# A fused layer on one Trainium2 core: transposes placed between products on TensorE

## The chip, the cores and the metric

The kernel runs on one core of a Trainium2 chip. Its time is the device time of one execution in microseconds (us); a TensorE product, a copy on ScalarE or VectorE, a GpSimd scatter and a DMA each show in the trace with a start and a duration.

## The reference

The input x is 8192 rows (16 x 512) of 256 numbers, all float32. Each row is layer-normalised to xn. The output is x plus two branches of xn:

- A state-space block: u = rmsnorm(xn); Bu = u B^T (64 states); a linear scan h_t = lam h_(t-1) + Bu_t along each sequence of 512 rows; y = h C^T + D_skip u; x1 = xn + y; z = rmsnorm(x1); ffn = (silu(z w1^T) * (z w3^T)) w2^T with 688 hidden columns; the block gives x1 + ffn.
- A mixture of 32 experts: the router picks for each row 8 of 32 experts (4 of 8 groups first) with weights; each expert computes (silu(r Wg) * (r Wu)) Wd with 128 hidden columns; a shared expert with 256 hidden columns is added.

## The kernel before, in words

Every engine runs its own program in the order in which it is written; programs meet only at semaphores (`wait_ge`, `then_inc`). There is no scheduler: the order in the text is the order on the engine.

**Groups.** The dense part goes by 16 groups of 512 rows. A group is `pe_group` on TensorE (L1517), `act_group` on ScalarE (L764) and `dve_group` on VectorE (L1277). It has 8 chunks s of 128 hidden columns: chunks 0 and 1 belong to the shared expert and read `xT`, chunks 2 to 7 to the feed-forward network and read `zT`; both are transposed rows, two halves c of 128 columns by 512 rows. Of a chunk `gu_product` (L1482) makes the gate and up products (2 x 2 matmuls of 512 columns, one PSUM bank each), ScalarE the silu (`gate_tile`), VectorE the product h (`h_tile`), and `down_product` (L1500) adds h times the down weights into banks 6 and 7, four matmuls of 256 columns. On TensorE the down product of chunk s - 1 follows the gate and up products of chunk s. The next group is prepared meanwhile: behind the gate and up products of chunk 1 `transpose_x` turns its eight 128 x 128 blocks of xn into banks 0 and 1 (ScalarE copies them to `xT`); behind the down product of chunk 6 `transpose_z` does the same with z. In the first group everything is one chunk later (`lag`). In the second half of the groups xn is made by VectorE at the start of the group before (`a1_norm`, L1166, from an x that SP has loaded again), and in the first half it lies ready.

**Stages.** After a start with layer norm and router, groups 0 to 7 run while GpSimd scatters the rows of the first 4096 tokens to their experts (256 scatters one after the other, L664). Then comes the expert stage: 272 pairs of 128-row tiles, sorted by expert. Groups 8 to 15 come last, beside the gathering of the experts' results.

**A pair of the expert stage.** On TensorE pair n is: `e_gu(n)` (L1590), the gate and up products of its two tiles; `r_transpose(n + 1)` (L1581), four 128 x 128 transposes of the next pair's rows into PSUM bank (n + 1) % 2; `e_down(n - 1)` (L1605), the down products of the pair before. Where both tiles have one expert (`one_expert`, 178 pairs) `e_gu` is 4 matmuls of 256 columns, otherwise (94 pairs) 8 of 128 columns. Each float32 matmul is two instructions in the trace, each transpose one. On ScalarE the loop is, in this order:

```
            for n in range(ALL):
                e_gate(n)
                if n + 1 < ALL:
                    rT_copy(n + 1)
                if n >= 1:
                    e_out(n - 1)
```

`e_gate(n)` (L820) waits for `egu_ready`, which the last matmul of `e_gu(n)` raises, and makes the silu. `rT_copy(n + 1)` (L815) waits for `rposed`, which the last of the four transposes raises, and copies the bank to `rT`; it raises `rT_ready`, for which `e_gu(n + 1)` waits. `e_out` (L832) scales a down product. VectorE copies the weights of pair n + 2 (L1346, after `egu_ready`), makes `eh` (L1354) and the other half of the scaling (L1365). SP loads the rows of pair m + 4 when pair m is transposed and its routing weights are copied (L513); the ring has four places.

Of the kernel before, what the change touches and what calls it, by code (L numbers as in the profile page):

```python
# [5 lines left out]
P = 128  # L6
# [9 lines left out]
DC = D // P  # L16
# [15 lines left out]
GT = 4  # L32
# [17 lines left out]
def build(nc, x, log_lambda, BT, CT, D_skip, ssm_w, ssm_w_col, ffn_w_col, w13T, w2T, gateT, gate_bias, wexp,  # L50
# [19 lines left out]
    RING = 4  # L70
# [23 lines left out]
    with ExitStack() as ctx:  # L94
# [267 lines left out]
        def lag(g):  # L362

            return 1 if g == 0 else 0
# [1042 lines left out]
        def _(pe):  # L1407
# [36 lines left out]
            def rank_product(half, b):  # L1444

                cols = sel.rearrange("p (t e) -> p e t", e=E)[:, b * E // 2:(b + 1) * E // 2, :]
                at_bank = 4 + 2 * b if half == 0 else 0
                mm(ps[:, at_bank, :], ones_bf[:, :], cols, start=True, stop=True)
                mm(ps[:, at_bank + 1, :], after[:, :], cols, start=True, stop=True).then_inc(ranks_ready, 1)

            def transpose_group(src, posed):
                for c in range(DC):
                    for t in range(GT):
                        last = tp(ps[:, c, t * P:(t + 1) * P], src[:, t, c * P:(c + 1) * P], ident[:, :])  # L1454
                last.then_inc(posed, 1)

            def transpose_x(n):
                if n > FIRST:
                    pe.wait_ge(xn_ready, n - FIRST)
                transpose_group(xn_of(n), xposed)  # L1460

            def transpose_z(n):
                pe.wait_ge(z_ready, n + 1)
                transpose_group(z, zposed)
# [14 lines left out]
                              start=True, stop=True)  # L1479
                last.then_inc(y_ready, 1)  # L1480

            def gu_product(g, s):  # L1482
                c0 = CH * g + s
                if c0 >= 2:
                    pe.wait_ge(h_made, c0 - 1)
                if s == CH - 1:
                    for c in range(DC):
                        last = mm(ps[0:UP_AT + REST, 2 + 2 * (s % 2), :], w13_last[:, c, :], zT[:, c, :],  # L1488
                                  start=c == 0, stop=c == DC - 1)
                else:  # L1490
                    src = xT if s < 2 else zT
                    w = shgu if s < 2 else w13
                    lo = P * (s if s < 2 else s - 2)
                    for u in range(2):
                        for c in range(DC):
                            last = mm(ps[:, 2 + 2 * (s % 2) + u, :], w[:, u, c, lo:lo + P], src[:, c, :],  # L1496
                                      start=c == 0, stop=c == DC - 1)
                last.then_inc(gu_ready, 1)

            def down_product(g, s):  # L1500

                c = CH * g + s
                pe.wait_ge(h_made, c + 1)
                if s == 0:
                    if g > 0:
                        pe.wait_ge(part_ready, g)
                    else:
                        pe.wait_ge(ranks_used, 2)
                        pe.wait_ge(down_loaded, 16 * DOWNS)
                for t in (0, 2, 1, 3):  # L1510
                    at_p = slice(0, P) if s < CH - 1 else rest_rows(t // 2)
                    w = shd[:, s, :] if s < 2 else w2[at_p, s - 2, :]
                    last = mm(ps[:, 6 + t // 2, (t % 2) * D:(t % 2 + 1) * D], h[c % HR][at_p, t * P:(t + 1) * P], w,  # L1513
                              start=s == 0 and t % 2 == 0, stop=s == CH - 1 and t % 2 == 1, skip_group_check=True)
                last.then_inc(down_done, 1)

            def pe_group(g, more):  # L1517
                for s in range(CH):
                    if g == 0 and s == 1:
                        pe.wait_ge(ranks_used, 1)  # L1520
                    if s == 2:
                        if g == 0:
                            transpose_z(0)
                            pe.wait_ge(w13_folded, 1)
                        pe.wait_ge(zT_ready, g + 1)
                        if g == FIRST:
                            pe.wait_ge(zT_reloaded, 16)
                    gu_product(g, s)
                    if more and s == 1 + lag(g):
                        pe.wait_ge(zT_ready, g + 1)  # L1530
                        transpose_x(g + 1)
                    if more and s == 2 + lag(g):
                        bu_product(g + 1)
                    if more and s == 4 + lag(g):
                        y_product(g + 1)
                    if g in (3, 4) and s == 6:
                        pe.wait_ge(sel_ready, 2)
                        pe.wait_ge(x1_ready, g + 2)
                        rank_product(1, g - 3)
                    if s >= 1:  # L1540
                        down_product(g, s - 1)
                if more:
                    if g in (3, 4):
                        pe.wait_ge(ranks_used, g)
                    transpose_z(g + 1)
                down_product(g, CH - 1)

            pe.wait_ge(consts_made, 1)
# [29 lines left out]
            def load_offsets(n):  # L1578
                pe.load(regs[n // 2 % 3], te_row[0:1, 2 * n:2 * n + 4])

            def r_transpose(n):  # L1581

                pe.wait_ge(rows_loaded[n % RING], 16 * (n // RING + 1))
                for s in range(2):
                    for c in range(DC):
                        j = 2 * c + s
                        last = tp(ps[:, n % 2, j * P:(j + 1) * P], rows[n % RING][:, s, c * P:(c + 1) * P], ident[:, :])  # L1587
                last.then_inc(rposed, 1)

            def e_gu(n):  # L1590

                pe.wait_ge(rT_ready, n + 1)
                pe.wait_ge(wgu_ready, n + 1)
                of_s = [(0, 2)] if one_expert(n) else [(0, 1), (1, 2)]
                for s, end in of_s:
                    for u in range(2):
                        for c in range(DC):
                            at_w = (2 * c + u) * INNER
                            last = mm(ps[:, 2 + n % 2, (2 * u + s) * P:(2 * u + end) * P],  # L1599
                                      wgu[n % 2][:, s, at_w:at_w + INNER],  # L1600
                                      rT[n % 2][:, (2 * c + s) * P:(2 * c + end) * P],
                                      start=c == 0, stop=c == DC - 1)
                last.then_inc(egu_ready, 1)

            def e_down(n):  # L1605

# [11 lines left out]

            pe.wait_ge(te_loaded, 16 * 2)
            pe.wait_ge(zT_ready, FIRST + 1)  # L1620
            r_transpose(0)
            pe.wait_ge(wexp_loaded, 16 * WEXP_LOADS)
            for n in range(ALL):
                if n % 2 == 0:
                    load_offsets(n)
                e_gu(n)
                if n + 1 < ALL:
                    r_transpose(n + 1)
                if n >= 1:
                    e_down(n - 1)  # L1630
            e_down(ALL - 1)
# [49 lines left out]
```

## Time and profile before

| | us |
|---|---|
| median of 3 runs | 1688.78 (1688.38 to 1689.52) |
| the profiled execution, its own time | 1687.59 |
| its span in the trace | 1685.8 |
| TensorE busy in the span | 1604.5 |
| GpSimd busy | 1048.3 |
| VectorE busy | 973.8 |
| ScalarE busy | 624.0 |
| expert stage, first product to the first of group 8 | 463.33 to 1320.70 |

All durations below come from the profiled execution. Its own time is its span and 1.8 us around it, and it is 1.2 us under the median of the runs. A busy TensorE is not a TensorE at its peak: matmuls overlap in the pipeline, so the distance between two starts is their cost, not the duration of one.

### The profile page before, as it was taken

How to read it: one execution, taken by the hardware profiler on the slowest of the kernel's cores; microseconds unless marked ns; L12 is line 12 of the kernel's file. 1: busy time of each engine (PE TensorE's matmuls, PEld its weight loads, DVE VectorE, ACT ScalarE, POOL GpSimd, SP SyncE). 2: the span in 40 equal slices, each digit the busy share in tenths (PEclk: the TensorE clock that was granted, in tenths of full speed). 3: DMA queues.
4: the chain of work that ended last, by engine and by line, in shares of the span. 5: the costliest groups of instructions: out<-in, count | busy, mean ns of one | idle time of the engine just before them, and what ended most of it. 6: DMA issues, size and time to landing. Idle time of an engine off the chain costs nothing.

```text
span 1685.8 us, 26594 instructions
## 1 busy us (share of the span) xinstructions
PE 1604.5 (95%) x8010; PEld 1174.7 (70%) x8010; DVE 973.8 (58%) x2829; ACT 624.0 (37%) x1299; POOL 1048.3 (62%) x1085
## 2 busy tenths in 40 slices
PE   5589999999799999999999999999999999999995
PEld 3445555555488888888999999888888555555553
DVE  7875553663344444445555677666666346666665
ACT  5522222222244444444444444444444222222220
POOL 4327777777777777772000776676664477777771
PEclk9699999999899999999999999999999999999998
DMA  5897434338789999997655999999998644444341
GB/s 182 302 338 249 145 143 142 124 132 309 296 289 295 298 292 298 292 300 225 179 179 177 279 298 280 297 293 295 292 290 275 197 124 126 131 116 119 113 116 50
DMA packets 262095, 374.11 MB, mean 222 GB/s; under 512 B 29858, under 2 KB 226498, under 8 KB 261700
## 3 DMA queue, kind: packets, MB, share of 16 engines
q1 hardware_dynamic: 204452, 220.28, 41.8%
q0 software_dynamic: 49152, 142.67, 25.6%
q10 hardware_dynamic: 8352, 9.47, 1.6%
q8 instruction: 67, 1.10, 0.3%
q14 instruction: 72, 0.59, 0.1%
HBM read 188.01 MB, written 184.29 MB: 221 GB/s over the span
## 4 chain that ended last, share of the span: by engine, by line
PE 69%; POOL 15%; DVE 8%; issue 5%; DMA 1%; ACT 1%; SPq 1%; DVEq 0%; POOLq 0%
PE ps L1599 30%; POOL sorted_rows L664 15%; PE ps L1615 14%; PE ps L1496 10%; PE ps L1587 7%; PE ps L1513 6%; DVE big L1250 1%; DVE bn L863 1%; PE ps L1488 1%; DMA big<-in_x 1%; PE ps L1454 1%; DVE xe L1250 1%; DMA parts<-arena 0%; PE ps L1478 0%; PE ps L1470 0%
## 5 line engine op out<-in xcount | busy, mean ns | idle before, releaser
L675 POOL DMA_INDIRECT xe<-results,slots x384 | 384.3, 1001 | 328.8 <-DMA results<-arena 181.1
L1599 PE MATMUL ps<-arena 128*128 128x128 f32 (+1 forms) x2928 | 545.1, 334 | 7.8 <-DVE arena L1346 7.1
L1599 PEld LDWEIGHTS ps<-arena 128*128 128x128 f32 x2928 | 431.9, 191 | 96.5 <-ACT arena L815 61.0
L1346 DVE COPY arena<-big 128x512 f32 x366 | 154.7, 444 | 327.4 <-PE ps L1599 292.4
L664 POOL DMA_INDIRECT sorted_rows<-big,slots x256 | 254.8, 995 | 107.0 <-issue 77.7
L664 POOL DMA_INDIRECT sorted_rows<-xe,slots x256 | 248.6, 971 | 78.0 <-issue 78.0
L1496 PE MATMUL ps<-arena,w 128*128 128x512 f32 x640 | 289.5, 595 | 1.2 <-issue 1.2
L1615 PE MATMUL ps<-big,arena 128*128 x1088 | 280.0, 380 | 0.3 <-DVE arena L1354 0.3
L761 ACT ACTIVATE arena<-ps 128x512 f32<-128x512 f32 (+1 forms) x128 | 76.3, 596 | 482.9 <-PE ps L1496 435.9
L820 ACT ACTIVATE arena<-ps 128x256 f32<-128x256 f32 x272 | 104.2, 383 | 366.3 <-PE ps L1599 366.3
L1225 DVE TENSOR_TENSOR arena<-arena,ps 128x512 f32<-128x512 f32 x112 | 76.9, 687 | 253.8 <-ACT arena L761 246.1
L1496 PEld LDWEIGHTS ps<-arena,w 128*128 128x128 f32 x640 | 122.1, 191 | 121.4 <-issue 117.4
L1615 PEld LDWEIGHTS ps<-big,arena 128*128 128x128 f32 x1088 | 185.6, 190 | 14.7 <-issue 0.7
L1513 PE MATMUL ps<-w,arena 128*128 128x256 f32 (+1 forms) x768 | 171.8, 388 | 0.0
L815 ACT ACTIVATE arena<-ps 128x512 f32<-128x512 f32 x272 | 162.4, 597 | 20.7 <-PE ps L1587 6.3
L1513 PEld LDWEIGHTS ps<-w,arena 128*128 128x128 f32 (+1 forms) x768 | 131.8, 191 | 54.3 <-issue 38.7
L1587 PE MATMUL ps<-ident,arena 128*128 128x128 f32 x1088 | 164.2, 274 | 4.7 <-DMA arena<-sorted_rows 4.7
L832 ACT ACTIVATE arena<-ps,wcol 128x256 f32<-128x256 f32 x272 | 128.7, 473 | 87.5 <-PE ps L1615 86.6
L1365 DVE TENSOR_SCALAR arena<-ps,wcol 128x256 f32<-128x256 f32 x272 | 131.2, 482 | 47.8 <-PE ps L1615 40.3
L675 POOL DMA_INDIRECT big<-results,slots x128 | 126.9, 992 | 39.0 <-issue 39.0
L1587 PEld LDWEIGHTS ps<-ident,arena 128*128 128x128 f32 x1088 | 133.8, 141 | 23.1 <-issue 5.2
L1496 PE MATMUL ps<-arena,shgu 128*128 128x512 f32 x256 | 115.3, 603 | 3.1 <-DVEq L959 2.2
(206 smaller groups left out, 1293.5 us busy)
## 6 DMA issues: line engine op xcount, KB each, us to landing
arena<-sorted_rows SPq DMA_DIRECT2D x272, 288.0 KB, 3.8
results<-arena SPq DMA_DIRECT2D x272, 256.0 KB, 3.9
big<-in_x SPq DMA_DIRECT2D x32, 512.0 KB, 5.2
sorted_rows<-big SPq DMA_DIRECT2D x1, 13536.0 KB, 62.8
sorted_rows<-big ACTq DMA_DIRECT2D x1, 9216.0 KB, 43.6
xe<-results,slots POOLq DMA_INDIRECT x384, 4.3
out<-xe SPq DMA_DIRECT2D x48, 128.0 KB, 4.7
big<-in_wexp SPq DMA_DIRECT2D x1, 5632.0 KB, 18.7
```

Of the source, the lines that this page charges most:

```text
L664: pool.indirect_dma_start(out=sorted_rows[0:(FIRST_HALF if half == 0 else NTILE) * P, :], out_offset=bass.IndirectOffsetOnAxis(ap=slots[:, ...
L675: pool.indirect_dma_start(out=gathered_at[place(i)][:, k, :], out_offset=None, in_=results[0:(FIRST_HALF if half == 0 else NTILE) * P, :], ...
L815: nc.scalar.activation(rT[n % 2], ps[:, n % 2, :], ACT.Copy).then_inc(rT_ready, 1)
L820: nc.scalar.activation(eg[n % 2], ps[:, 2 + n % 2, 0:2 * P].rearrange("p (s i) -> p s i", s=2), ACT.Silu).then_inc(eg_ready, 1)
L832: nc.scalar.activation(ey[n % RING][:, 0, :], ps[:, 4 + 2 * (n % 2), 0:D], ACT.Copy, scale=wcol[:, n % RING, 0:1]).then_inc(ey_act, 1)
L1346: last = nc.vector.tensor_copy(wgu[n % 2][:, s, :], big[:, ds(at_w, 4 * INNER)])
L1365: tsc(ey[n % RING][:, 1, :], ps[:, 5 + 2 * (n % 2), 0:D], wcol[:, n % RING, 1:2], None, ALU.mult).then_inc(ey_dve, 1)
L1496: last = mm(ps[:, 2 + 2 * (s % 2) + u, :], w[:, u, c, lo:lo + P], src[:, c, :], start=c == 0, stop=c == DC - 1)
L1513: last = mm(ps[:, 6 + t // 2, (t % 2) * D:(t % 2 + 1) * D], h[c % HR][at_p, t * P:(t + 1) * P], w, start=s == 0 and t % 2 == 0, stop=s == ...
L1587: last = tp(ps[:, n % 2, j * P:(j + 1) * P], rows[n % RING][:, s, c * P:(c + 1) * P], ident[:, :])
L1599: last = mm(ps[:, 2 + n % 2, (2 * u + s) * P:(2 * u + end) * P], wgu[n % 2][:, s, at_w:at_w + INNER], rT[n % 2][:, (2 * c + s) * P:(2 * c ...
L1615: last = mm(ps[:, 4 + 2 * (n % 2) + s, 0:D], eh[n % 2][:, s, :], big[:, ds(at_w + 2 * D, D)], start=True, stop=True)
```

## The change

On TensorE alone, transposes are put between other products; no other engine's program changes.

- Expert stage: the four transposes of pair n + 1 stand inside `e_gu(n)`: one after each matmul of a one-expert pair, one after every second matmul of a two-expert pair. `egu_ready` is still raised by the last matmul; the fourth transpose comes behind it and raises `rposed`. The wait for the rows of pair n + 1 (`rows_here`) now stands ahead of `e_gu(n)`.
- Groups, x: the eight transposes of the next group's xn stand inside the gate and up products of chunk 1 (chunk 2 in group 0), two after each matmul. The waits for `zT_ready` and `xn_ready` now stand ahead of that chunk's products; `gu_ready` is raised by the last product, ahead of the last two transposes.
- Groups, z: the eight transposes of the next group's z stand inside the down product of chunk 6, two after each matmul; the wait for `z_ready` (and in groups 3 and 4 for `ranks_used`) stands ahead of it.

```diff
--- before.py
+++ after.py
@@ -1448,15 +1448,23 @@
                 mm(ps[:, at_bank, :], ones_bf[:, :], cols, start=True, stop=True)
                 mm(ps[:, at_bank + 1, :], after[:, :], cols, start=True, stop=True).then_inc(ranks_ready, 1)
 
+            def transpose_two(src, posed, j):
+
+                for t in (2 * (j % 2), 2 * (j % 2) + 1):
+                    last = tp(ps[:, j // 2, t * P:(t + 1) * P], src[:, t, j // 2 * P:(j // 2 + 1) * P], ident[:, :])
+                if j == 3:
+                    last.then_inc(posed, 1)
+
             def transpose_group(src, posed):
-                for c in range(DC):
-                    for t in range(GT):
-                        last = tp(ps[:, c, t * P:(t + 1) * P], src[:, t, c * P:(c + 1) * P], ident[:, :])
-                last.then_inc(posed, 1)
-
-            def transpose_x(n):
+                for j in range(4):
+                    transpose_two(src, posed, j)
+
+            def xn_here(n):
                 if n > FIRST:
                     pe.wait_ge(xn_ready, n - FIRST)
+
+            def transpose_x(n):
+                xn_here(n)
                 transpose_group(xn_of(n), xposed)
 
             def transpose_z(n):
@@ -1479,7 +1487,7 @@
                               start=True, stop=True)
                 last.then_inc(y_ready, 1)
 
-            def gu_product(g, s):
+            def gu_product(g, s, x_between=False):
                 c0 = CH * g + s
                 if c0 >= 2:
                     pe.wait_ge(h_made, c0 - 1)
@@ -1495,9 +1503,14 @@
                         for c in range(DC):
                             last = mm(ps[:, 2 + 2 * (s % 2) + u, :], w[:, u, c, lo:lo + P], src[:, c, :],
                                       start=c == 0, stop=c == DC - 1)
-                last.then_inc(gu_ready, 1)
-
-            def down_product(g, s):
+                            if x_between:
+                                if (u, c) == (1, DC - 1):
+                                    last.then_inc(gu_ready, 1)
+                                transpose_two(xn_of(g + 1), xposed, DC * u + c)
+                if not x_between:
+                    last.then_inc(gu_ready, 1)
+
+            def down_product(g, s, z_between=False):
 
                 c = CH * g + s
                 pe.wait_ge(h_made, c + 1)
@@ -1512,7 +1525,10 @@
                     w = shd[:, s, :] if s < 2 else w2[at_p, s - 2, :]
                     last = mm(ps[:, 6 + t // 2, (t % 2) * D:(t % 2 + 1) * D], h[c % HR][at_p, t * P:(t + 1) * P], w,
                               start=s == 0 and t % 2 == 0, stop=s == CH - 1 and t % 2 == 1, skip_group_check=True)
-                last.then_inc(down_done, 1)
+                    if t == 3:
+                        last.then_inc(down_done, 1)
+                    if z_between:
+                        transpose_two(z, zposed, (0, 2, 1, 3).index(t))
 
             def pe_group(g, more):
                 for s in range(CH):
@@ -1525,10 +1541,11 @@
                         pe.wait_ge(zT_ready, g + 1)
                         if g == FIRST:
                             pe.wait_ge(zT_reloaded, 16)
-                    gu_product(g, s)
-                    if more and s == 1 + lag(g):
+                    x_between = more and s == 1 + lag(g)
+                    if x_between:
                         pe.wait_ge(zT_ready, g + 1)
-                        transpose_x(g + 1)
+                        xn_here(g + 1)
+                    gu_product(g, s, x_between)
                     if more and s == 2 + lag(g):
                         bu_product(g + 1)
                     if more and s == 4 + lag(g):
@@ -1537,12 +1554,13 @@
                         pe.wait_ge(sel_ready, 2)
                         pe.wait_ge(x1_ready, g + 2)
                         rank_product(1, g - 3)
+                    z_between = more and s == CH - 1
+                    if z_between:
+                        pe.wait_ge(z_ready, g + 2)
+                        if g in (3, 4):
+                            pe.wait_ge(ranks_used, g)
                     if s >= 1:
-                        down_product(g, s - 1)
-                if more:
-                    if g in (3, 4):
-                        pe.wait_ge(ranks_used, g)
-                    transpose_z(g + 1)
+                        down_product(g, s - 1, z_between)
                 down_product(g, CH - 1)
 
             pe.wait_ge(consts_made, 1)
@@ -1578,20 +1596,25 @@
             def load_offsets(n):
                 pe.load(regs[n // 2 % 3], te_row[0:1, 2 * n:2 * n + 4])
 
-            def r_transpose(n):
+            def r_transpose(n, j):
+
+                s, c = j % 2, j // 2
+                last = tp(ps[:, n % 2, j * P:(j + 1) * P], rows[n % RING][:, s, c * P:(c + 1) * P], ident[:, :])
+                if j == 3:
+                    last.then_inc(rposed, 1)
+
+            def rows_here(n):
 
                 pe.wait_ge(rows_loaded[n % RING], 16 * (n // RING + 1))
-                for s in range(2):
-                    for c in range(DC):
-                        j = 2 * c + s
-                        last = tp(ps[:, n % 2, j * P:(j + 1) * P], rows[n % RING][:, s, c * P:(c + 1) * P], ident[:, :])
-                last.then_inc(rposed, 1)
 
             def e_gu(n):
 
                 pe.wait_ge(rT_ready, n + 1)
                 pe.wait_ge(wgu_ready, n + 1)
+                if n + 1 < ALL:
+                    rows_here(n + 1)
                 of_s = [(0, 2)] if one_expert(n) else [(0, 1), (1, 2)]
+                done = 0
                 for s, end in of_s:
                     for u in range(2):
                         for c in range(DC):
@@ -1600,7 +1623,11 @@
                                       wgu[n % 2][:, s, at_w:at_w + INNER],
                                       rT[n % 2][:, (2 * c + s) * P:(2 * c + end) * P],
                                       start=c == 0, stop=c == DC - 1)
-                last.then_inc(egu_ready, 1)
+                            done += 1
+                            if done == 4 * len(of_s):
+                                last.then_inc(egu_ready, 1)
+                            if n + 1 < ALL and done % len(of_s) == 0:
+                                r_transpose(n + 1, done // len(of_s) - 1)
 
             def e_down(n):
 
@@ -1618,14 +1645,14 @@
 
             pe.wait_ge(te_loaded, 16 * 2)
             pe.wait_ge(zT_ready, FIRST + 1)
-            r_transpose(0)
+            rows_here(0)
+            for j in range(4):
+                r_transpose(0, j)
             pe.wait_ge(wexp_loaded, 16 * WEXP_LOADS)
             for n in range(ALL):
                 if n % 2 == 0:
                     load_offsets(n)
                 e_gu(n)
-                if n + 1 < ALL:
-                    r_transpose(n + 1)
                 if n >= 1:
                     e_down(n - 1)
             e_down(ALL - 1)
```

## Rows read from the trace of the kernel before

**Rows 1.** Page, part 1: busy us (share of span), instructions, each engine.

```profile
PE 1604.5 (95%) x8010; PEld 1174.7 (70%) x8010; DVE 973.8 (58%) x2829; ACT 624.0 (37%) x1299; POOL 1048.3 (62%) x1085
```

**Rows 2.** Page, part 4: shares of the chain that ended last.

```profile
PE 69%; POOL 15%; DVE 8%; issue 5%; DMA 1%; ACT 1%; SPq 1%; DVEq 0%; POOLq 0%
```

**Rows 3.** Chain of waits around 450 us: start, us, what.

```profile
452.05 8.28 DMA parts<-arena
...
463.33 3.75 PE ps L1599 x8
```

**Rows 4.** Windows: length; busy PE, PEld, DVE, ACT, POOL; clock, DMA, GB/s.

```profile
463.00:468.00 5.00, 4.60 (x12) 3.41 (x12) 1.60 (x8) 0.41 (x2) 3.78 (x5) 0.51 0.89 318
...
465.00:1320.00 855.00, 853.92 (x5097) 732.97 (x5096) 485.63 (x1578) 394.32 (x815) 494.75 (x499) 1.00 0.86 269
```

**Rows 5.** Timeline of PE, one-expert pair: start, us, engine, line, operation.

```profile
599.54 1.98 PE L1599 MATMUL ps<-arena 128*128 128x256 f32 x8
601.36 0.60 PE L1587 MATMUL ps<-ident,arena 128*128 128x128 f32 x4
601.79 1.03 PE L1615 MATMUL ps<-big,arena 128*128 x4
602.66 1.98 PE L1599 MATMUL ps<-arena 128*128 128x256 f32 x8
```

**Rows 6.** Timeline of ACT, the same pair.

```profile
601.56 0.38 ACT L820 ACTIVATE arena<-ps 128x256 f32<-128x256 f32 x1 [1.29 <-PE ps L1599]
601.99 0.60 ACT L815 ACTIVATE arena<-ps 128x512 f32<-128x512 f32 x1
```

**Rows 7.** Timeline of ACT, a two-expert pair.

```profile
1004.85 0.38 ACT L820 ACTIVATE arena<-ps 128x256 f32<-128x256 f32 x1 [1.35 <-PE ps L1599]
1005.29 0.60 ACT L815 ACTIVATE arena<-ps 128x512 f32<-128x512 f32 x1
```

**Rows 8.** Waits, 465 to 1320 us: us in total, times, longest.

```profile
PEld ps L1599 <- ACT arena L815: 61.0, 271, 1.1
```

**Rows 9.** Timeline of ACT in group 7: silu, then a waiting instruction.

```profile
438.24 0.60 ACT L761 ACTIVATE arena<-ps 128x512 f32<-128x512 f32 x1 [5.83 <-PE ps L1496]
438.74 0.41 ACT L743 ACTIVATE arena<-arena 128x256 f32<-128x256 f32 x1
```

**Rows 10.** Groups by line and form, weight loads: busy us, mean ns, idle before.

```profile
L1599 PEld LDWEIGHTS ps<-arena 128*128 128x128 f32 x2928 | 431.9, 191 | 96.5 <-ACT arena L815 61.0 <-issue 7.5
...
L1587 PEld LDWEIGHTS ps<-ident,arena 128*128 128x128 f32 x1088 | 133.8, 141 | 23.1 <-issue 5.2
...
L1470 PEld LDWEIGHTS ps<-arena,bT 128*64 128x64 f32 x128 | 8.0, 141 | 14.3 <-issue 12.1
```

**Rows 11.** Page, part 6: DMA issues, KB each, us to landing.

```profile
arena<-sorted_rows SPq DMA_DIRECT2D x272, 288.0 KB, 3.8
```

**Rows 12.** Timeline of PE in group 8.

```profile
1320.70 7.11 PE L1496 MATMUL ps<-arena,shgu 128*128 128x512 f32 x16 [0.83 <-DVE arena L1365]
1328.95 1.06 PE L1454 MATMUL ps<-ident,big 128*128 128x128 f32 x8 [1.14 <-DVE big L873]
```

**Rows 13.** Timeline of DVE in group 8: xn of group 9.

```profile
1327.29 1.51 DVE L873 TENSOR_SCALAR big<-big,rstd,nmr 128x256 f32<-128x256 f32 x4 [6.84 <-DMA big<-in_x]
```

**Rows 14.** Timeline of PE in group 10.

```profile
1409.36 7.13 PE L1496 MATMUL ps<-arena,shgu 128*128 128x512 f32 x16
```

**Rows 15.** Timeline of DVE in group 10: xn of group 11.

```profile
1411.65 1.38 DVE L873 TENSOR_SCALAR big<-big,rstd,nmr 128x256 f32<-128x256 f32 x4 [0.15 <-DVE big L1237]
```

**Rows 16.** Timeline of DVE, the last of z for group 11.

```profile
1448.76 0.34 DVE L1213 TENSOR_SCALAR arena<-arena,rz 128x256 f32<-128x256 f32 x1
```

**Rows 17.** Timeline of PE, down product of chunk 6, group 10.

```profile
1449.59 1.89 PE L1513 MATMUL ps<-w,arena 128*128 128x256 f32 x8
```

**Rows 18.** Timeline of PE, group 0: the transposes of z.

```profile
140.02 1.83 PE L1454 MATMUL ps<-ident,arena 128*128 128x128 f32 x8 [3.04 <-DVE arena L1213]
```

**Rows 19.** Timeline of PE between group 7 and the first pair.

```profile
455.14 1.09 PE L1587 MATMUL ps<-ident,arena 128*128 128x128 f32 x4 [4.66 <-DMA arena<-sorted_rows]
```

## The prediction, made before the changed kernel ran

> **What bounds the kernel now.** I read the busy times first, then the chain that ended last, then the waits of the expert stage, and last the start times inside one pair. TensorE (PE) is busy 95% of the span [rows 1] and holds 69% of the chain [rows 2]; the reader is to see that nothing else comes near, and that the rest of the chain is GpSimd (POOL, 15%). POOL's part lies in the first half: its scatters run one after the other, and behind the last of them a store of 8.28 us ends at 460.33, after which the first pair starts at 463.33 [rows 3]. From there to 1320 us PE is busy 853.92 of 855 us at a granted clock of 1.00, which is the level of 2.4 GHz [rows 4].
>
> That busy share hides a wait. In a one-expert pair the starts are 599.54 (products), 601.36 (four transposes), 601.79 (four down passes of 256 columns), 602.66 (the next pair's products) [rows 5]: a period of 3.12 us. A down pass costs (602.66 - 601.79) / 4 = 0.216, a transpose (601.79 - 601.36) / 4 = 0.109. The eight product passes have 256 columns too and should take 8 x 0.216 = 1.73; they take 1.82. The 0.09 is the start: the first weight load waited for ScalarE's copy L815, as it does 271 times [rows 8]. On ScalarE the silu of the pair, L820, runs from 601.56 to 601.94, the copy of the transposed rows, L815, from 601.99 to 602.59 [rows 6]; the two-expert pair has the same picture, 1004.85 to 1005.23 and 1005.29 to 1005.89 [rows 7]. So ScalarE's two steps end just as PE runs out of work. Before the change two things release the copy at almost the same time: the last transpose (0.05 behind the end of the silu) and the silu itself, which stands ahead of the copy in ScalarE's program.
>
> **The change in a pair.** What it removes: the four transposes between the last product and the down passes. What it adds: three of them ahead of the last product, the fourth behind it. The number of instructions on PE is the same.
>
> The chain from pair to pair is now: last product pass, silu, copy, next pair's first load. Its parts:
> - Three transposes now stand ahead of the last product: 3 x 0.109 = +0.327. At the borders of the run of four (products into transposes, transposes into down passes) the distances in rows 5 leave no room for a cost of changing over, so I add none. No row shows a transpose alone between two products, so I bound it: from 0 (hidden altogether) to 0.109; that 0.109 is also what a transpose costs just ahead of a down pass, so I take it.
> - The copy no longer waits for the last transpose; it follows the silu. Back to back, ScalarE starts the next instruction before the one before has ended: L743, which also has a wait, starts at 438.74, and the silu ahead of it ends at 438.84 [rows 9], so 0.10 earlier. Today the copy starts 0.05 (one-expert) to 0.06 (two-expert) after the silu's end. It moves up by 0.05 + 0.10 = 0.15 relative to the silu. The other bound is that nothing overlaps here: it moves up by 0 to 0.05.
> - All else in the chain keeps its length: pass to silu (601.36 - 0.216 to 601.56: 0.42), silu 0.38, copy 0.60, copy to the first pass 0.16 (602.59 to 602.66 + 0.09).
>
> So a pair grows by 0.327 - 0.155 = 0.17 us, in both kinds of pair, since both terms are the same in both. Check on the whole of a one-expert pair: last pass starts after 7 x 0.216 + 0.327 = 1.84; silu from 2.26 to 2.64; copy from 2.54 to 3.14; next pair at 3.30 to the accuracy of these rows, against 3.12. PE's own work is 1.73 + 0.44 + 0.87 = 3.04, so PE now stands idle for about a quarter of a microsecond per pair where it stood 0.09. What is late is no longer the transposes but the silu ahead of the copy: the transposes are ready early and nobody may use them. The last pair has no transposes ahead of it: 271 x 0.17 = **+46.1 us**.
>
> What else moves in a pair. `egu_ready` comes 0.33 later; VectorE's weight copies of pair n + 2 and `eh` hang on it, both needed a pair later, with over 2 us to spare. The wait for the rows of pair n + 1 moves ahead of `e_gu(n)`, 1.8 us earlier. The loads are issued four pairs ahead and land after 3.8 us [rows 11]; even three periods of 3.12 are 9.4, so nothing. Queued behind that wait on PE are `e_gu(n)` and `e_down(n - 1)`, so a late load would cost its lateness in full.
>
> **The change in the groups.** The sixteen transposes of a group are moved, not added, and by the 0.109 above a place between products costs them nothing more. `gu_ready` of chunk 1 comes six transposes later (0.65), and its consumer has more than a chunk of room. What counts is the waits that move ahead.
> - Group 8, x: `xn_ready` is raised when L873 ends, at 1328.80, because its x comes late [rows 13]. Now PE does both shared products first (1320.70 plus 16 passes, 6.9 us) and then waits 1.14 for the transposes at 1328.95 [rows 12]. Afterwards the second product, half of those 6.9, waits too, starts at 1328.95 and lies behind the wait instead of ahead of it: **+3.4**. PE stands still for 4.7 us instead of 1.1. After a stop of 7.11 us before 463.33 the granted clock was 0.51 (1.2 GHz) and eight passes took 3.75 instead of 1.82 [rows 3 to 5], so I add **+1.9**; the bounds are 0 and that.
> - Groups 10 to 14, x: L873 ends at 1413.03 [rows 15], the second product starts at 1409.36 + 3.5 = 1412.9 [rows 14]. It would now wait for xn and start about 0.15 after it: +0.3, five times, **+1.5**. Group 9 has its xn earlier.
> - z: z is ready at 1449.10 [rows 16], the down product of chunk 6 starts at 1449.59 [rows 17]. The wait moves to this point and is met by then: 0. If VectorE came 0.5 later, it would cost the difference.
> - First half: group 0 waits 3.04 for z before its transposes [rows 18]; the down product of chunk 6 (1.7) will now stand behind that wait, with the clock low for a while. But at the end of the half PE waits 4.66 us for the first scattered rows [rows 19] and again until 463.33, and that end is set by POOL, so all of it is hidden: 0, at most a microsecond if group 0 loses more than this cover.
>
> **Sum.** 46.1 + 3.4 + 1.9 + 1.5 = 52.9. On the profiled execution's 1687.6 that is 1740.5; it lies 1.2 under the median of the runs, so 1741.7 against 1688.8.
>
> **Rivals.**
> 1. *Transposes between products cost next to nothing.* Place: the three ahead of the last product. For it: a transpose's weight load is 0.141 long, a product's 0.191; the load of 64 columns is 0.141 too [rows 10], so a transpose's load is about 0.05 shorter, and its 0.109 might be set by the next load rather than by its own streaming. Against: ahead of a down pass, whose load is a full one, it costs 0.109 as well. It decides at 0.052: three transposes at 0.155 / 3 leave the period as it is. At half of 0.109 the pairs gain or lose nothing (3 x 0.055 - 0.155 = 0.01, 3 us) and the groups' 6.8 stay: 1698. At 0 the pairs fall by 0.155: -42, with the groups 1653.6. Chance 0.08 (0.05 of it below the time of before).
>    The Trainium skill, "TensorE: Matmul & The Clock Gate", Part 2, says that PE pulls weight loads ahead of matmuls in flight; if that reached across a lone transpose, its 128 columns at 2.4 GHz would be an estimated 0.053 us and the pairs would stay about as they are. No row here shows it.
> 2. *The wait at the head of a pair goes.* The transposes are ready earlier, so the copy comes earlier and the 0.09 goes 271 times: -24, with the groups 1671. For it: the wait is there, and the copy ends it [rows 8]. Against: the copy can't pass the silu in ScalarE's program, and the silu waits for the last product. Chance 0.02.
> 3. *The clock falls.* PE gets a gap of about 0.25 us in each pair. For it: after long stops the clock was 0.51 [rows 4]. Against: gaps of 0.09 in each pair left it at 1.00. If one pair in ten ran at half speed, whose work of 3.04 becomes 6.08, that is 27 x 2.8 = 76 on top: 1818. Chance 0.05.
>
> **How the numbers follow.** The forecast case has 0.85: 1741.7, with its own range from 1725 (the lone transpose at 0.09) to 1760 (the copy gains only 0.08). The 8-in-10 range reaches down to part of rival 1 and up to the full lack of overlap (271 x 0.155 = 42 would be 1784, which I take only in part): 1712 to 1772. About 0.2% (3 us) is what a measurement of this kernel can tell from no change. Faster: rival 1 at its low end and rival 2, 0.07. The same: 0.02. Slower: 0.91.
>
> **What would show it.** Right: in the changed trace the one-expert period is 3.29 and the other 0.17 longer than now, L815 starts 0.10 before the end of L820, the first load of a pair waits some 0.4 us for L815 (0.22 now, 61.0 / 271), and a lone transpose costs 0.109. Group 8 stands still until 1328.95 plus the shift. Wrong: a period of 3.12 or less, a copy that starts before the silu, transposes that add less than 0.05, or a granted clock under 1.00 between the first and the last pair.

## The result, and the profile after

The changed kernel takes 1741.12 us (median of 4 runs, 1740.14 to 1744.72) against 1688.58 for the kernel before: a ratio of 1.0314 (95% interval 1.0296 to 1.0332), slower. The forecast was 1741.7. The profiled execution has a span of 1738.4 us, 52.6 more than before.

The busy times and the chain of the changed kernel's page, to be held against [rows 1, 2]:

```profile
PE 1654.6 (95%) x8010; PEld 1145.7 (66%) x8010; DVE 963.8 (55%) x2829; ACT 593.9 (34%) x1299; POOL 1067.4 (61%) x1085
...
PE 70%; POOL 15%; DVE 7%; issue 5%; DMA 2%; SPq 1%; ACT 1%; DVEq 0%; POOLq 0%
```

Nothing in them shows what went wrong. PE is busy 95% as before, with the same 8010 instructions, and its busy time has grown by 50 us without any work being added. A pass is drawn 0.38 us long while the next starts 0.22 after it, so most of a short stall lies under the drawn end of the pass before it. The loss shows in the start times. The timeline of PE over one one-expert pair of the changed kernel (start, us, engine, line; L1622 are the gate and up products, L1602 the transposes, L1642 the down products), to be held against [rows 5]:

```profile
610.11 0.70 PE L1622 MATMUL ps<-arena 128*128 128x256 f32 x2
610.64 0.27 PE L1602 MATMUL ps<-ident,arena 128*128 128x128 f32 x1
610.75 0.60 PE L1622 MATMUL ps<-arena 128*128 128x256 f32 x2
611.19 0.27 PE L1602 MATMUL ps<-ident,arena 128*128 128x128 f32 x1
...
612.38 1.03 PE L1642 MATMUL ps<-big,arena 128*128 x4
613.40 0.70 PE L1622 MATMUL ps<-arena 128*128 128x256 f32 x2
```

The pair's period is 613.40 - 610.11 = 3.29 us, where it was 3.12. A lone transpose takes 610.75 - 610.64 = 0.11, as much as one of the four in a row did. Four down passes cost 0.87, but the next pair's products start 1.02 after the first of them, 0.15 late, and their first pass takes 0.10 longer than the later ones (0.70 for two passes against 0.60): together the stall of a quarter of a microsecond. ScalarE in the same pair, to be held against [rows 6], and in a two-expert pair, to be held against [rows 7]:

```profile
612.47 0.38 ACT L820 ACTIVATE arena<-ps 128x256 f32<-128x256 f32 x1 [1.79 <-PE ps L1622]
612.75 0.59 ACT L815 ACTIVATE arena<-ps 128x512 f32<-128x512 f32 x1
...
1004.12 0.38 ACT L820 ACTIVATE arena<-ps 128x256 f32<-128x256 f32 x1 [1.85 <-PE ps L1622]
1004.40 0.59 ACT L815 ACTIVATE arena<-ps 128x512 f32<-128x512 f32 x1
```

The silu ends at 612.85, and the copy has started 0.10 before that, at 612.75; the two-expert pair has the same 0.10. No idle time stands before the copy: it has waited for nothing but its place in the program. Over the whole stage, how long the weight loads (PEld) waited for the copy (us in total, times, longest), to be held against [rows 8], and the stage's window (length; busy of PE, PEld, DVE, ACT, POOL; clock, DMA, GB/s), to be held against [rows 4]:

```profile
PEld ps L1622 <- ACT arena L815: 105.7, 270, 1.2
```

```profile
465.00:1364.00 899.00, 898.15 (x5091) 707.14 (x5091) 475.00 (x1575) 364.74 (x813) 511.17 (x499) 1.00 0.83 256
```

The first weight load of a pair now waits 105.7 / 270 = 0.39 us for the copy; it was 0.23. The granted clock stayed at 1.00, its upper level of 2.4 GHz, over this stage with that gap in every pair. The first product of group 8 comes 46.2 us later (1366.93 instead of 1320.70); the first pair began 0.2 later (463.57 instead of 463.33), so the stage itself has grown by 46.0.

Group 8 of the changed kernel, PE and VectorE, to be held against [rows 12, 13] (L1504 are the groups' gate and up products, L1526 the down products):

```profile
1366.93 3.67 PE L1504 MATMUL ps<-arena,shgu 128*128 128x512 f32 x8 [0.83 <-DVE arena L1365]
1374.92 1.86 PE L1504 MATMUL ps<-arena,shgu 128*128 128x512 f32 x2 [4.32 <-issue]
...
1381.00 1.89 PE L1526 MATMUL ps<-shd,arena 128*128 128x256 f32 x8
```

```profile
1373.44 1.38 DVE L873 TENSOR_SCALAR big<-big,rstd,nmr 128x256 f32<-128x256 f32 x4 [6.76 <-DMA big<-in_x]
```

The second product starts 0.10 after L873 has ended (1374.82); the profile names no releaser for it ("issue"), but `xn_here` stands right ahead of it. From its start to the down product it takes 6.08. The window from 1374 to 1380 has a clock of 0.72:

```profile
1374.00:1380.00 6.00, 5.08 (x13) 2.39 (x14) 1.41 (x4) 0.00 (x0) 4.48 (x6) 0.72 1.09 328
```

### The profile page after: what moved, and what is told of

It reads as the page before. It is cut to its first block, busy times and chain, and to the rows that moved or that the text cites. A ratio compares the mean times of both kernels' runs of the same rounds, so it can differ in the third digit from the quotient of the medians.

```text
span 1738.4 us, 26615 instructions
## 1 busy us (share of the span) xinstructions
PE 1654.6 (95%) x8010; PEld 1145.7 (66%) x8010; DVE 963.8 (55%) x2829; ACT 593.9 (34%) x1299; POOL 1067.4 (61%) x1085
## 4 chain that ended last, share of the span: by engine, by line
PE 70%; POOL 15%; DVE 7%; issue 5%; DMA 2%; SPq 1%; ACT 1%; DVEq 0%; POOLq 0%
PE ps L1622 31%; POOL sorted_rows L664 15%; PE ps L1642 14%; PE ps L1504 10%; PE ps L1602 7%; PE ps L1526 5%; DVE big L1250 1%; DMA big<-in_x 1%; DVE bn L863 1%; PE ps L1496 1%; PE ps L1454 1%; DVE xe L1250 1%; DMA parts<-arena 0%; PE ps L1486 0%; PE ps L1478 0%
## 5 line engine op out<-in xcount | busy, mean ns | idle before, releaser
L1622 PE MATMUL ps<-arena 128*128 128x128 f32 (+1 forms) x2928 | 639.6, 336 | 7.9 <-DVE arena L1346 7.0
L675 POOL DMA_INDIRECT xe<-results,slots x384 | 392.5, 1022 | 358.4 <-DMA results<-arena 200.0
L1622 PEld LDWEIGHTS ps<-arena 128*128 128x128 f32 x2928 | 412.5, 191 | 154.0 <-ACT arena L815 105.7
L664 POOL DMA_INDIRECT sorted_rows<-xe,slots x256 | 257.8, 1007 | 78.0 <-issue 78.0
L1602 PE MATMUL ps<-ident,arena 128*128 128x128 f32 x1088 | 297.0, 274 | 3.5 <-DMA arena<-sorted_rows 3.5
L1504 PE MATMUL ps<-arena,w 128*128 128x512 f32 x640 | 288.3, 592 | 1.4 <-ACT arena L752 1.4
L1642 PE MATMUL ps<-big,arena 128*128 x1088 | 280.0, 380 | 0.3 <-DVE arena L1354 0.3
L1642 PEld LDWEIGHTS ps<-big,arena 128*128 128x128 f32 x1088 | 185.6, 190 | 28.0 <-issue 0.7
L1504 PEld LDWEIGHTS ps<-arena,w 128*128 128x128 f32 x640 | 121.3, 190 | 119.0 <-issue 114.9
L1526 PE MATMUL ps<-w,arena 128*128 128x256 f32 (+1 forms) x768 | 179.9, 387 | 5.4 <-DVE arena L1213 4.7
L1602 PEld LDWEIGHTS ps<-ident,arena 128*128 128x128 f32 x1088 | 154.3, 142 | 22.3 <-issue 3.9
L1526 PEld LDWEIGHTS ps<-w,arena 128*128 128x128 f32 (+1 forms) x768 | 128.2, 190 | 57.8 <-issue 35.0
L1504 PE MATMUL ps<-arena,shgu 128*128 128x512 f32 x256 | 126.7, 618 | 6.6 <-issue 4.3
```

The lines of the kernel that those rows point to most:

```text
L664: pool.indirect_dma_start(out=sorted_rows[0:(FIRST_HALF if half == 0 else NTILE) * P, :], out_offset=bass.IndirectOffsetOnAxis(ap=slots[:, ...
L675: pool.indirect_dma_start(out=gathered_at[place(i)][:, k, :], out_offset=None, in_=results[0:(FIRST_HALF if half == 0 else NTILE) * P, :], ...
L1642: last = mm(ps[:, 4 + 2 * (n % 2) + s, 0:D], eh[n % 2][:, s, :], big[:, ds(at_w + 2 * D, D)], start=True, stop=True)
```

## The experiments

Two theories were set against each other at first. **A**, that of the prediction: the transposes ahead of a pair's last product lengthen the chain last product, silu, copy, next pair; the copy can't use the transposes earlier, since the silu stands ahead of it on ScalarE. **C**: a transpose between products costs TensorE by itself. Others were that the groups' waits carry the loss (B), or that the copy lacks its data (D). The transposes' places in the pair stand in the edits below as a table of which of the four stand behind each quarter of the matmuls; the change itself is `((0,), (1,), (2,), (3,))`.

### The pairs alone, and the groups alone

Of each edit only the lines that matter are shown; line numbers differ from kernel to kernel, so the lines of TensorE are named with the rows. The first run takes only the change of the expert stage (`r_transpose`, `rows_here`, `e_gu` and their calls), the second only that of the groups (`transpose_two`, `gu_product`, `down_product`, `pe_group`). A third takes the groups' part and leaves group 8 as it was:

```diff
-                    if x_between:
+                    if x_between and g != FIRST:
                         pe.wait_ge(zT_ready, g + 1)
                         xn_here(g + 1)
-                    gu_product(g, s, x_between)
+                    gu_product(g, s, x_between and g != FIRST)
+                    if x_between and g == FIRST:
+                        transpose_x(g + 1)
```

> Only the expert stage has the change; the groups are as before. Theory A (the copy stands behind the silu on ScalarE, and three transposes stand ahead of the last product): the pair's periods are 3.29 (one expert) and 3.34 (two experts) against 3.12 and 3.17 before, in all +46, about 1735. Rival B (the loss lies in the waits that the groups now meet earlier): close to before, 1689 to 1692.

> Only the groups have the change; the expert stage is as before. Theory A: the pairs keep 3.12 and 3.17; group 8 waits for its late x ahead of the second product (+3.4) and then runs with a low clock for a while (+1.9), groups 10 to 14 wait 0.3 each (+1.5); the first half stays hidden. About 1695. Rival E (the groups cost nothing, or gain from transposes hidden between wide products): 1689 or less.

> The groups alone, but group 8 keeps its eight transposes behind the second product. Theory A: the 5 of group 8 go, 1.5 stay: about 1690. Rival F (the loss of the groups is spread over all groups, by the places between the products): about 1694.

| kernel | us | ratio to before (95% interval) |
|---|---|---|
| pairs alone | 1733.13 | 1.0266 (1.0246 to 1.0286) |
| groups alone | 1697.77 | 1.0051 (1.0035 to 1.0067) |
| groups without group 8 | 1690.72 | 1.0004 (0.9995 to 1.0013) |

The two parts add up to the whole (2.7% and 0.5% against 3.1%). B falls: the pairs carry the loss, and their periods (medians over the stage, one and two experts) are 3.291 and 3.342 in the pairs alone, 3.118 and 3.175 in the groups alone. E and F, the rivals in the expectations, fall too: the groups cost something, and of it nearly all is in group 8; in the medians what is left without it can't be told from nothing. PE in group 8, with the groups' part and with group 8 left as it was, each beginning with the second half of the shared products or the transposes behind them:

```profile
1329.34 2.05 PE L1504 MATMUL ps<-arena,shgu 128*128 128x512 f32 x2 [4.27 <-issue]
```

```profile
1329.65 1.09 PE L1454 MATMUL ps<-ident,big 128*128 128x128 f32 x8 [0.95 <-DVE big L873]
```

Both wait for the same x (in the groups alone L873 ends at 1329.23); in the first a whole product of 3.4 us is still to be made after it, in the second it lies ahead of the wait.

### The copy ahead of the silu

The pairs as changed, and on ScalarE:

```diff
             for n in range(ALL):
-                e_gate(n)
                 if n + 1 < ALL:
                     rT_copy(n + 1)
+                e_gate(n)
```

> The expert stage as changed, and on ScalarE the copy of pair n + 1 stands ahead of the silu of pair n; the groups are as before. Theory A: the copy is now released by the fourth transpose, which ends as long after the pair's start as before the change, so the periods go back to 3.12 and 3.17 and the time to that of before, 1689, give or take 3. Rival C (a transpose between products costs TensorE more than one in a run of four, whatever ScalarE does): no gain, 1735.

It took 1690.45, a ratio of 1.0014 (1.0004 to 1.0024). ScalarE in its pairs (L1584 are this kernel's transposes):

```profile
601.57 0.60 ACT L815 ACTIVATE arena<-ps 128x512 f32<-128x512 f32 x1 [1.74 <-PE ps L1584]
602.07 0.38 ACT L820 ACTIVATE arena<-ps 128x256 f32<-128x256 f32 x1
602.49 0.47 ACT L832 ACTIVATE arena<-ps,wcol 128x256 f32<-128x256 f32 x1
604.70 0.60 ACT L815 ACTIVATE arena<-ps 128x512 f32<-128x512 f32 x1 [1.74 <-PE ps L1584]
```

The copy is now released by a transpose (L1584), and the period is 604.70 - 601.57 = 3.13: 42.7 of the 45.0 us that the pairs alone had lost are back, with every transpose still in its place among the products. C falls: TensorE's program is that of the pairs alone, line for line, and only ScalarE's order differs. The copy now hangs on the fourth transpose, which stands behind the last product, and the period does not fall below that of before (medians 3.125 and 3.117).

### Two, and four, transposes ahead of the last product

```diff
-                                r_transpose(n + 1, done // len(of_s) - 1)
+                                for j in ((), (), (0, 1), (2, 3))[done // len(of_s) - 1]:
+                                    r_transpose(n + 1, j)
```

and for four `((0, 1), (2,), (3,), ())`.

> As the first run, but two transposes stand ahead of the last product (behind the third quarter of the products) and two behind it, instead of three and one. Theory A: one transpose less in the chain, 0.109 off the periods, 3.18 and 3.23; 271 x 0.06 = 17 over before, about 1705. Rival C: the places between products stay two, so two thirds to all of the loss stays, 1720 to 1735.

> As the first run, but all four transposes stand ahead of the last product, none behind it: the copy can't be late for want of a transpose. Theory A: one transpose more in the chain, 0.109 on the periods, 3.40 and 3.45; 271 x 0.28 = 76 over before, about 1764. Rival D (the copy is late because the fourth transpose is late): the copy comes earlier and the time falls under 1735.

They took 1702.94 (ratio 1.0082, 1.0059 to 1.0104) and 1765.36 (1.0451, 1.0428 to 1.0474). ScalarE with two, then with four ahead (L1604 are the gate and up products):

```profile
600.82 0.38 ACT L820 ACTIVATE arena<-ps 128x256 f32<-128x256 f32 x1 [1.57 <-PE ps L1604]
601.10 0.59 ACT L815 ACTIVATE arena<-ps 128x512 f32<-128x512 f32 x1
...
604.00 0.39 ACT L820 ACTIVATE arena<-ps 128x256 f32<-128x256 f32 x1 [1.57 <-PE ps L1604]
```

```profile
601.84 0.38 ACT L820 ACTIVATE arena<-ps 128x256 f32<-128x256 f32 x1 [2.01 <-PE ps L1604]
602.12 0.59 ACT L815 ACTIVATE arena<-ps 128x512 f32<-128x512 f32 x1
...
605.24 0.38 ACT L820 ACTIVATE arena<-ps 128x256 f32<-128x256 f32 x1 [2.01 <-PE ps L1604]
```

Periods of 3.18, 3.29 (the change) and 3.40: each transpose more ahead of the last product is 0.11 us on the pair, which is what a transpose costs. With four ahead no transpose stands behind the last product any more, so the copy can't lack its data, and the kernel is at its slowest: D falls too.

### The transposes of the pair after next

If it is the place and not the readiness that counts, transposes made a whole pair earlier must still cost when they stand ahead of the last product, and must cost nothing where they don't. Three kernels turn pair n + 2 while pair n is worked on (both of the first two pairs are turned ahead of the loop). One keeps the change's places inside `e_gu(n)`:

```diff
-                            if n + 1 < ALL and done % len(of_s) == 0:
-                                r_transpose(n + 1, done // len(of_s) - 1)
+                            if n + 2 < ALL and done % len(of_s) == 0:
+                                r_transpose(n + 2, done // len(of_s) - 1)
```

One is the kernel before with its four in a row moved behind the down products:

```diff
                 e_gu(n)
-                if n + 1 < ALL:
-                    r_transpose(n + 1)
                 if n >= 1:
                     e_down(n - 1)
+                if n + 2 < ALL:
+                    r_transpose(n + 2)
```

One puts them between products again, two behind each down product of `e_down(n - 1)`:

```diff
+                    if turned < ALL:
+                        for j in (2 * s, 2 * s + 1):
+                            r_transpose(turned, j)
```

> As the changed pairs, three transposes ahead of the last product and one behind it, but they are those of pair n + 2, so the data that the copy needs lies there a whole pair ahead. The groups are as before. Theory A: it is the place ahead of the last product that counts, not when the data is ready: periods 3.29 and 3.34, about 1733. Rival D (the copy is late for want of its data): back to 1689 or less.

> The kernel before, with one edit: the four transposes are those of pair n + 2 and stand behind the down products of pair n - 1, ahead of the products of pair n + 1; ScalarE's program is unchanged, the groups too. Theory A: no transpose lies between the last product and the silu, nor is the copy released late; the chain would allow 1.51 + 0.42 + 0.38 - 0.10 + 0.60 + 0.16 = 2.97, so TensorE's own work sets the period: 3.03 and 3.09, 0.085 less than before, 271 times: -23, about 1665. Rival G (the copy stays the limit since it stands behind the silu): period 3.12, 1689.

> As the early transposes (pair n + 2), but they stand between products again: two behind each of the two down products of pair n - 1. The groups are as before. Theory A: nothing is added ahead of the last gate and up product, so TensorE's own work sets the period, 3.03 and 3.09 as with the four in a row, about 1668. Rival C (a place between products costs by itself): four places are now two, a cost of the size of the change's shows as 1690 or more.

| transposes of pair n + 2 | us | ratio to before (95% interval) |
|---|---|---|
| between the gate and up products | 1735.78 | 1.0271 (1.0250 to 1.0291) |
| in a row behind the down products | 1668.15 | 0.9871 (0.9856 to 0.9886) |
| between the down products | 1666.92 | 0.9863 (0.9847 to 0.9879) |

ScalarE of the first (products L1604): the copy comes 0.10 before the end of the silu and the period is 606.22 - 602.93 = 3.29, just as with the change, though its data has been there for a pair:

```profile
602.93 0.38 ACT L820 ACTIVATE arena<-ps 128x256 f32<-128x256 f32 x1 [1.79 <-PE ps L1604]
603.21 0.59 ACT L815 ACTIVATE arena<-ps 128x512 f32<-128x512 f32 x1
...
606.22 0.38 ACT L820 ACTIVATE arena<-ps 128x256 f32<-128x256 f32 x1 [1.79 <-PE ps L1604]
```

PE and ScalarE of the second (L1587 transposes, L1599 gate and up products, L1615 down products):

```profile
601.41 0.60 PE L1587 MATMUL ps<-ident,arena 128*128 128x128 f32 x4
601.85 1.89 PE L1599 MATMUL ps<-arena 128*128 128x256 f32 x8
603.57 1.03 PE L1615 MATMUL ps<-big,arena 128*128 x4
604.44 0.60 PE L1587 MATMUL ps<-ident,arena 128*128 128x128 f32 x4
```

```profile
600.75 0.39 ACT L820 ACTIVATE arena<-ps 128x256 f32<-128x256 f32 x1 [1.64 <-PE ps L1599]
601.03 0.59 ACT L815 ACTIVATE arena<-ps 128x512 f32<-128x512 f32 x1
```

The eight products take 603.57 - 601.85 = 1.72, with no wait at their head, and the period is 3.03: TensorE's own work. The copy ends at 601.62, 0.23 before the products that need it, though it still stands behind the silu: G falls. PE of the third (L1584, L1602, L1620 in the same order), with two transposes behind each down product:

```profile
600.30 0.59 PE L1620 MATMUL ps<-big,arena 128*128 x2
600.73 0.38 PE L1584 MATMUL ps<-ident,arena 128*128 128x128 f32 x2
600.95 0.60 PE L1620 MATMUL ps<-big,arena 128*128 x2
601.38 0.38 PE L1584 MATMUL ps<-ident,arena 128*128 128x128 f32 x2
601.60 1.89 PE L1602 MATMUL ps<-arena 128*128 128x256 f32 x8
...
603.33 0.59 PE L1620 MATMUL ps<-big,arena 128*128 x2
```

Again 3.03. So transposes between these products have no cost beyond their 0.109; ahead of the product for which another engine waits, that cost is the chain's. These two beat the kernel before by 1.3 to 1.4%; their intervals overlap, so they can't be told apart.

Something else is late once in the second of the three, VectorE (L1250 are its sums of gathered results) and then PE around 940 us:

```profile
938.86 1.23 DVE L1250 TENSOR_TENSOR xe<-xe 128x1024 f32<-128x1024 f32 x1 [2.79 <-DMA xe<-results,slots]
```

```profile
942.48 1.13 PE L1615 MATMUL ps<-big,arena 128*128 x4 [1.99 <-DVE arena L1354]
```

The sums are tied to numbers of pairs; with shorter pairs this one comes before its gather, VectorE waits 2.79 for it (the kernel before has one such wait, of 0.7), and TensorE 1.99 behind it. One more kernel takes the version with the transposes between the down products, starts the sums 8 pairs later and lets them follow each other a little closer; that version ran again beside it.

```diff
-            ... if FIRST_HALF // 2 + 6 + j * 15 // 16 == n]
+            ... if FIRST_HALF // 2 + 14 + j * 14 // 16 == n]
```

> The transposes of pair n + 2 between the down products, as the best so far, and VectorE's sums of gathered results begin 8 pairs later and follow each other a little closer (every 14/16 of a pair instead of 15/16). In the best so far VectorE waited for a gather ahead of a sum in some pairs around 940 us (one such wait is 2.8 us long), and TensorE for VectorE behind it, since the pairs now reach the sums earlier than the gathers. If these waits are what the stage lost against 271 times the period, about 3 us go: 1664. If VectorE's closer sums delay its products instead, no change or more.

> The transposes of pair n + 2 between the down products once more, beside the run with later sums: 1667.

With later sums it took 1665.58 (0.9862, 0.9845 to 0.9878), the version beside it 1666.79 (0.9869, 0.9853 to 0.9886). The intervals overlap almost wholly: whether the later sums help is not settled. There was little to gain: the version beside it shows no wait for a gather ahead of a sum in its pairs at all (one of 0.9 us in its first run), while VectorE's weight copies waited 6.8 us behind the sums where they waited 3.2.

## Why the prediction was right, point by point

The parts as the profiled execution has them, 46.0 in the stage, 4.9 in group 8, 1.5 in groups 10 to 14 and 0.2 ahead of the first pair, add up to the 52.6 by which its span grew; 52.9 had been worked out.

- **The pair.** Said: three transposes ahead of the last product, +0.327, the copy 0.155 earlier, +0.17 for both kinds of pair, +46.1 in all. Measured: 3.117 to 3.291 (one expert) and 3.175 to 3.341 (two experts), medians over the stage, so +0.174 and +0.166; the stage +46.0. The lone transpose costs 0.109 as assumed, not the 0.053 of the estimate in rival 1 (steps of 0.11 in the runs with two, three and four ahead), and the copy starts 0.103 before the silu ends. The Trainium skill, "ScalarE: Activation LUTs", section "What ACT_TABLE_LOAD costs", says that back-to-back activations overlap by about 93 ns; here it was 103 to 104 ns from silu to copy, and 103 from copy to silu where the copy stood first, and the measured figure is the one to use. From rows 5 as printed a pass comes to 0.218 and a transpose to 0.108; 0.216 and 0.109, which the prediction writes, are what the start times in ns give.
- **Room elsewhere.** The load of the rows and VectorE's weight copies were put at nothing. The weight load's wait for the copy is the one wait that grew at the pairs' head (61.0 to 105.7 us), the loads of the rows still land after 3.8 us, and when the copy stood first the period fell back to 3.13 with the early wait for the rows still in place.
- **Group 8.** Said: +3.4 for the second product behind the wait, +1.9 for the low clock. From the first product of group 8 to that of group 9 it was 44.63 before and is 49.55: +4.9, not 5.3. The second product behind the wait cost the 3.4. From its start to the down product it takes 6.08, where the same work takes 4.39 at the upper clock (group 10 of the changed kernel, 1464.24 to 1468.63), so the clock cost 1.7; and x came 0.2 earlier after the first product (7.89 instead of 8.10), which no step had foreseen. That the clock's term came so near is luck: 1.9 was the price of another stop, 7.1 us, before other work, eight passes of 256 columns, and with the groups alone the same term was 2.7, above the upper bound that the prediction gave it.
- **Groups 10 to 14.** Said: +0.3 each. From first product to first product, group 10 went from 43.99 to 44.30; over the five groups it is +1.5. The run without group 8 has 44.30 in the same five groups; its median (1.0004) is in accord, but its interval holds zero as well.
- **z and the first half.** Said: nothing. The down product of chunk 6 starts after z as it did; in group 0 PE waited 4.73 us for z, group 0 grew by 1.4 (56.8 to 58.2, first product to first product), and the stop ahead of the first pair shrank from 4.66 [rows 19] to 3.54, so the cover held. The first pair starts at 463.57 instead of 463.33; in the kernels whose first half is as before it starts anywhere from 461.91 to 465.13:

```profile
139.37 1.13 PE L1526 MATMUL ps<-w,arena 128*128 128x256 f32 x2 [4.73 <-DVE arena L1213]
...
455.47 1.09 PE L1602 MATMUL ps<-ident,arena 128*128 128x128 f32 x4 [3.54 <-DMA arena<-sorted_rows]
```

- **The rivals.** Transposes that cost next to nothing: no, 0.109 each. The wait at the head of a pair goes: no, it grew; it does go when the transposes are taken off the chain altogether: 3.03 instead of 3.12 in a pair. The clock falls: not in the pairs, 1.00 from 465 to 1364 us.

## What to carry to other kernels

Where an engine's instruction must wait for the last of a run of products, work put in between those products delays that instruction by its full cost, here 0.11 us per transpose and pair; put it behind the last of them, or where what comes after it has time to spare. Before moving work to make a result ready earlier, look at what stands ahead of its consumer in the consumer's program: here the silu did, and readiness bought nothing. And read start-to-start distances: the busy share of TensorE was 95% in both kernels.

## What the runs showed of the hardware that was not expected

- TensorE's busy share does not show a stall of 0.26 us in each of 271 pairs: in the stage it was 853.92 of 855 us before and 898.15 of 899 after. The weight loads' busy time over the span does move the other way, from 1174.7 to 1145.7, but only the idle time before them (96.5 to 154.0 us at the products' line) names the releaser.
- The same stop of 4.3 us in group 8 cost different amounts. From the second product to the down product it takes 6.08 in the changed kernel and 7.13 with the groups alone (1329.34 to 1336.47), where the same work takes 4.39 at the upper clock. In the six microseconds from just before the restart the granted clock was 0.72 in the changed kernel, as shown above, and 0.51 with the groups alone:

```profile
1329.00:1335.00 6.00, 5.66 (x10) 2.72 (x11) 0.83 (x2) 0.00 (x0) 4.48 (x6) 0.51 1.09 322
```

So the low clock cost 1.7 us in one and 2.7 in the other, and a single profile gives this term only to a microsecond. What decides between the two was not tried. The profiled execution of the groups alone is 8.1 us longer than that of the kernel before (spans of 1693.9 and 1685.8): 5.9 in group 8, 1.5 in groups 10 to 14, and 0.7 in a later first pair. In the medians they cost 7.8 (1697.77 against 1689.92; by the interval 5.9 to 11.3), which does not exclude the 6.8 that were worked out.
